# Bidirectional stage: the turned context is loaded, two steps move to ScalarE, small products go into column groups

**Trace summary.** The page is one execution under the profiler, slowest core; times in us unless marked ns, Lnnn a source line. Parts: engine busy times, 40 slices in busy tenths (PEclk is TensorE's granted clock), DMA queues, the critical chain, the costliest instruction groups (busy, mean ns, idle before and its releaser), DMA issues. The chain is left out here.

```text
span 854.4 us, 14448 instructions
## 1 busy us (share of the span) xinstructions
PE 679.3 (80%) x5145; PEld 482.6 (56%) x5145; DVE 459.2 (54%) x1313; ACT 314.7 (37%) x701; POOL 317.6 (37%) x407
## 2 busy tenths in 40 slices
PE   6999988999999701279999999348999999991692
PEld 3656645555555400236666665237888888871571
DVE  5655566777777367522111110035777887752582
ACT  2334327777777522232222222044344444210120
POOL 4101013333333220234444422343444666534175
PEclk9999999999999955579999999755999999986697
DMA  8469814665661185243545432361123311011672
GB/s 264 156 139 227 176 54 94 135 130 130 127 127 53 51 226 7 74 139 72 132 84 121 85 60 25 61 198 50 54 71 100 99 44 53 33 47 62 204 254 73
DMA packets 99134, 91.68 MB, mean 107 GB/s; under 512 B 21702, under 2 KB 95049, under 8 KB 99060
## 3 DMA queue, kind: packets, MB, share of 16 engines
q1 hardware_dynamic: 89848, 74.31, 34.5%
q0 software_dynamic: 9216, 16.46, 8.7%
HBM read 52.94 MB, written 38.05 MB: 106 GB/s over the span
## 5 line engine op out<-in xcount | busy, mean ns | idle before, releaser
L608 ACT ACTIVATE probs<-pb,b_key_cols 128x512 f32<-128x512 f32 x128 | 92.7, 779 | 16.5 <-PE pb L778 16.5
L1303 POOL DMA_INDIRECT scratch_resid<-y,s_idx x32 | 50.4, 1574 | 91.9 <-DVE y L1352 91.9
L476 DVE TENSOR_REDUCE neg_max<-pb 128x4 f32<-128x512 f32 x128 | 81.7, 680 | 3.0 <-PE pb L758 3.0
L1423 PE MATMUL pd<-w_dn,mid 128*128 128x256 f32 x320 | 73.3, 384 | 0.0
L1400 PE MATMUL pd<-gT,w_up 128*128 128x512 f32 x160 | 72.3, 608 | 0.9 <-DVE gT L1334 0.9
L1370 ACT ACTIVATE mid<-pd,b_up 128x512 f32<-128x512 f32 x40 | 27.5, 687 | 113.1 <-PE pd L1400 113.0
L1423 PEld LDWEIGHTS pd<-w_dn,mid 128*128 128x128 f32 x320 | 59.5, 190 | 12.7 <-issue 5.3
L1294 POOL DMA_INDIRECT rows<-scratch_rows,s_idx x32 | 31.1, 971 | 62.4 <-POOLq L49 50.1
L1352 DVE TENSOR_SCALAR y<-pd,gate 128x256 f32<-128x256 f32 x32 | 15.5, 484 | 68.7 <-PE pd L1423 61.9
L1400 PEld LDWEIGHTS pd<-gT,w_up 128*128 128x128 f32 x160 | 31.1, 195 | 37.5 <-issue 37.1
L357 POOL CAST nm_parts<-neg_max 128x16 bf16<-128x16 f32 x32 | 6.3, 196 | 122.0 <-DVE neg_max L476 122.0
(11 more groups left out here) (320 smaller groups left out, 1520.1 us busy)
## 6 DMA issues: line engine op xcount, KB each, us to landing
qs<-scratch_qparts SPq DMA_DIRECT2D x48, 128.0 KB, 4.5
ks<-scratch_kparts SPq DMA_DIRECT2D x48, 128.0 KB
w_dn<-in_W_down SPq DMA_DIRECT2D x8, 640.0 KB
scratch_slots<-s_zero SPq DMA_DIRECT2D x1, 4160.0 KB, 15.7
g_rows<-scratch_slots SPq DMA_DIRECT2D x8, 520.0 KB, 4.9
c_in<-in_ctx SPq DMA_DIRECT2D x8, 512.0 KB, 6.3
s_x<-in_x SPq DMA_DIRECT2D x8, 512.0 KB, 7.1
scratch_resid<-s_x SPq DMA_DIRECT2D x16, 256.0 KB, 3.1
```

Of the source, the lines that this page charges most:

```text
L476: V.tensor_reduce(neg_max[:, h:h + 4], ps_s[b][:].rearrange("p (h k) -> p h k", h=4), AX.X, ALU.max, negate=True).then_inc(max_s, 1)
L608: A.activation(probs[2 * u + b][:], ps_st[b][:].rearrange("p (h q) -> p h q", h=4), ACT.Exp, bias=key_cols[:, 1, t:t + 1], scale=key_cols[ ...
L1303: pool.indirect_dma_start(out=T["resid"], out_offset=bass.IndirectOffsetOnAxis(ap=S["idx"][:, e, c:c + 1], axis=0), in_=y[e % 2][:, c, :], ...
L1423: ins = nc.tensor.matmul(here(c), mid[e % 2][m][:, c * P:(c + 1) * P], w_dn[e % 2][:, m, :], start=False, stop=(m == MT - 2))
```

**Old kernel.**

| | us |
|---|---|
| median of 3 runs | 858.76 |
| lowest, highest | 855.48, 861.85 |
| profiled execution: own time, span | 856.13, 854.4 |
| PE busy | 679.3 (80%) |
| DVE busy | 459.2 (54%) |
| ACT busy | 314.7 (37%) |
| POOL busy | 317.6 (37%) |

**Reference program.**

```python
def _L1_xattn_ref(encoder_hc, decoder_hq, w_sim, b_sim, W_qv, b_qv):
    # encoder_hc = layernorm(x), decoder_hq = ctx_1024; both (32, 128, 256)
    w1, w2, w3 = (w_sim[:d], w_sim[d:2 * d], w_sim[2 * d:])
    Sim = (encoder_hc @ w1)[:, :, None] + (decoder_hq @ w2)[:, None, :] \
        + jnp.einsum('bid,bjd->bij', encoder_hc * w3, decoder_hq) + b_sim[0]
    A = jax.nn.softmax(Sim, axis=2)
    hq_hat = jnp.einsum('bij,bjd->bid', A, decoder_hq)
    Batt = jax.nn.softmax(jnp.max(Sim, axis=2), axis=1)
    hc_bar = jnp.einsum('bi,bid->bd', Batt, encoder_hc)[:, None, :]
    hc_hat = jnp.broadcast_to(hc_bar, encoder_hc.shape)
    feats = jnp.concatenate([encoder_hc, hq_hat, encoder_hc * hq_hat, encoder_hc * hc_hat], axis=-1)
    return feats @ W_qv + b_qv

x = x + tanh(g_xattn[0]) * _L0_xattn_ref(layernorm(x), ctx_1024, ctx_1024, mask, ...)   # 16 heads
x = x + tanh(g_ffn[0]) * _L0_ffn_ref(layernorm(x), ...)                                 # expert choice, 8 experts
x = x + tanh(g_xattn[1]) * _L1_xattn_ref(layernorm(x), ctx_1024, ...)                   # above
x = x + tanh(g_ffn[1]) * _L1_ffn_ref(layernorm(x), wg, W, b)                            # first choice, 8 experts
```

**Patch.** The first stage stores its turned context (4 MB of f32) to a scratch tensor, and the bidirectional stage loads it instead of turning the context again. The weighing of the turned encoder and the division of the softmax go from VectorE to ScalarE. The product with `w1` leaves GpSimd and ScalarE: it is accumulated on TensorE together with the row maxima. The logits and the context mean are formed in column groups of 32 (`SLOTW`) with the small operand stationary, and transposed back. Every engine's loop has a new order. PSUM banks are shared differently. The cut diff:

```diff
+            def store_turned(q):
+                sp.wait_ge(ct_s, 2 * q + 2)
+                sp.dma_start(T["ctxT"].rearrange("(h p) t -> p h t", p=P)[:, :, q * QT:(q + 1) * QT], cT[q % 2][:]).then_inc(cT_out[q % 2], 16)
 
...
+                store_turned(q)
...
             sp.wait_ge(x1_out, 16 * TILES)
+            for i in range(2):
...
-        ps_e, ps_c, ps_s, ps_o, ps_m = ps[0:2], ps[2:4], ps[4], ps[5:7], ps[7]
-        ps_x3, ps_hq, ps_cnt = ps_e, ps_c, ps_o[1]
+        ps_e, ps_hq, ps_s, ps_o, ps_m = ps[0:2], ps[2:4], ps[4], ps[5:7], ps[7]
+        ps_x3, ps_lgT, ps_lg, ps_cnt = ps_hq, ps_e[0][:, 0:P], ps_e[1][:, 0:P], ps_m
+        ps_v, ps_batt, ps_hc, ps_hcT = ps_m[:, 0:P], ps_m[:, P:2 * P], ps_m[:, 2 * P:], ps_m[:, 0:2 * P]
...
+            def load_cT(q):
+                if q >= 2:
+                    sp.wait_ge(sim_ps, q - 1)
+                sp.dma_start(cT[q % 2][:], cT_t[:, :, q * QT:(q + 1) * QT]).then_inc(cT_in[q % 2], 16)
...
-                    pool.wait_ge(enc_s, QUAD * (u + 1))
-                    if u >= 1:
-                        pool.wait_ge(s1_s, QUAD * u)
-                    G.tensor_tensor(prod[:], enc[u % 2][:], over_d(w1_row[:]), ALU.mult).then_inc(prod_s, 1)
                 if is_quad(s + 2):
                     inverse_deviation(s + 2)
...
             def row_max(q):
                 dve.wait_ge(sim_ps, q + 1)
                 V.tensor_reduce(neg_max[q % 2][:], ps_s[:].rearrange("p (t j) -> p t j", t=QUAD), AX.X, ALU.max, negate=True).then_inc(max_s, 1)
-                dve.wait_ge(s1_s, QUAD * (q + 1))
                 dve.wait_ge(max_s, q + 1)
-                V.scalar_tensor_tensor(v[:], s1[q % 2][:], b_sim[:], neg_max[q % 2][:], ALU.add, ALU.subtract).then_inc(v_s, 1)
+                if q >= 1:
+                    dve.wait_ge(v_ps, q)
+                V.tensor_scalar(top_wide[:], neg_max[q % 2][:].unsqueeze(2).broadcast_to([P, QUAD, SLOTW]), b_sim[:], None,
+                                ALU.subtract).then_inc(top_s, 1)
 
...
             def weights_of_keys(q):
                 dve.wait_ge(exp_s, QUAD * (q + 1))
+                if q >= 1:
+                    dve.wait_ge(an_s, QUAD * q)
                 V.reciprocal(inv[:], row_sum[q % 2][:]).then_inc(inv_s, 1)
-                dve.wait_ge(inv_s, q + 1)
-                V.tensor_tensor(a_n[:], a_w[q % 2][:], inv[:].unsqueeze(2).broadcast_to([P, QUAD, P]), ALU.mult).then_inc(an_s, 1)
 
...
             def weights_of_rows(q):
                 dve.wait_ge(vexp_s, q + 1)
                 V.reciprocal(v_inv[:], v_sum[:]).then_inc(vinv_s, 1)
-                dve.wait_ge(vinv_s, q + 1)
-                V.tensor_scalar(v_row[:], v_exp[:], v_inv[:], None, ALU.mult).then_inc(vrow_s, 1)
 
             def column_weights(q):
                 dve.wait_ge(batt_ps, q + 1)
-                V.tensor_copy(batt[:], ps_m[:, 0:QUAD]).then_inc(batt_s, 1)
+                V.tensor_copy(batt[:], ps_batt).then_inc(batt_s, 1)
+
+            def context_rows(q):
+                dve.wait_ge(hc_ps, q + 1)
+                dve.wait_ge(vinv_s, q + 1)
+                V.tensor_scalar(hc_row[:], ps_hc, v_inv[:], None, ALU.mult).then_inc(hrow_s, 1)
...
-            def weigh(q):
-                for h in range(HALVES):
-                    dve.wait_ge(encT_s, 2 * q + h + 1)
-                    V.tensor_scalar(encW[:, h, :], encT[q % 2][:, h, :], w_sim[:, 2, h:h + 1], w_sim[:, 1, h:h + 1],
-                                    ALU.mult, ALU.add).then_inc(encW_s, 1)
 
...
             for s in range(FIRST, LAST):
-                if is_quad(s):
-                    row_max(s)
-                if is_quad(s - 2):
-                    scaled_logits(s - 2)
-                if is_quad(s):
-                    weights_of_keys(s)
-                if is_quad(s):
-                    top_of_rows(s)
                 if is_quad(s - 3):
                     put(s - 3)
                 if is_quad(s):
-                    weights_of_rows(s)
-                if is_quad(s - 1):
-                    residual(s - 1, 0)
-                if is_quad(s - 2):
-                    choose(s - 2)
+                    row_max(s)
                 if is_quad(s + 2):
                     statistics(s + 2)
                 if s == -2:
-                    dve.wait_ge(w_s, 80)
+                    dve.wait_ge(w_s, 64)
+                    V.tensor_copy(w1_wide[:], w_sim[:, 0, :].unsqueeze(2).broadcast_to([P, HALVES, SLOTW])).then_inc(mid_s, 1)
                     dve.wait_ge(mid_ps, 1)
                     for h in range(HALVES):
-                        V.scalar_tensor_tensor(wg_mid[:, h, :], ps_m[:, 0:E], -1.0 / D, wg[:, h, :], ALU.mult, ALU.add).then_inc(mid_s, 1)
+                        V.scalar_tensor_tensor(wg_wide[:, h, 0:E], ps_m[:, 0:E], -1.0 / D, wg[:, h, :], ALU.mult, ALU.add).then_inc(mid_s, 1)
+                if is_quad(s):
+                    weights_of_keys(s)
+                    top_of_rows(s)
+                if is_quad(s + 2):
+                    shifts(s + 2)
                 if is_quad(s - 1):
-                    residual(s - 1, 1)
+                    residual(s - 1, 0)
                 if is_quad(s):
+                    weights_of_rows(s)
                     column_weights(s)
-                if is_quad(s - 1):
-                    moments_of_result(s - 1)
+                if is_quad(s - 2):
+                    scaled_logits(s - 2)
+                    choose(s - 2)
                 if s == 0:
                     dve.wait_ge(wf_s, 16)
                 if is_quad(s):
+                    context_rows(s)
                     context_columns(s)
                     fold(s, 0)
                     fold(s, 1)
-                if is_quad(s + 1):
-                    weigh(s + 1)
+                if is_quad(s - 1):
+                    residual(s - 1, 1)
+                    moments_of_result(s - 1)
                 if is_quad(s):
                     fold(s, 2)
                     fold(s, 3)
-                if is_quad(s + 2):
-                    shifts(s + 2)
...
             for s in range(FIRST, LAST):
+                u = s - 2
+                if is_quad(s):
+                    act.wait_ge(max_s, s + 1)
+                    if s >= 2:
+                        act.wait_ge(an_s, QUAD * (s - 1))
+                    for t in range(QUAD):
+                        A.activation(a_w[s % 2][:, t, :], ps_s[:, t * P:(t + 1) * P], ACT.Exp, bias=neg_max[s % 2][:, t:t + 1],
+                                     accum_out=row_sum[s % 2][:, t:t + 1]).then_inc(exp_s, 1)
+                if is_quad(u):
+                    act.wait_ge(x3_ps, u + 1)
+                    if u >= 1:
+                        act.wait_ge(lgT_ps, u)
+                    for h in range(HALVES):
+                        A.activation(x3T[:, h, :], ps_x3[h][:], ACT.Copy).then_inc(x3T_s, 1)
+                if is_quad(s):
+                    act.wait_ge(inv_s, s + 1)
+                    if s >= 1:
+                        act.wait_ge(at_ps, s)
+                    for t in range(QUAD):
+                        A.activation(a_n[:, t, :], a_w[s % 2][:, t, :], ACT.Copy, scale=inv[:, t:t + 1]).then_inc(an_s, 1)
                 if is_quad(s + 1):
                     normalise(s + 1)
                 if is_quad(s):
-                    act.wait_ge(max_s, s + 1)
-                    if s >= 2:
-                        act.wait_ge(an_s, s - 1)
-                    for t in range(QUAD):
-                        A.activation(a_w[s % 2][:, t, :], ps_s[:, t * P:(t + 1) * P], ACT.Exp, bias=neg_max[s % 2][:, t:t + 1],
-                                     accum_out=row_sum[s % 2][:, t:t + 1]).then_inc(exp_s, 1)
-                if is_quad(s - 2):
-                    act.wait_ge(sub_s, s - 1)
-                    A.activation(prob[:], prob[:], ACT.Exp).then_inc(pexp_s, 1)
-                if is_quad(s):
                     act.wait_ge(vtop_s, s + 1)
-                    A.activation(v_exp[:], ps_m[0:QUAD, 0:P], ACT.Exp, bias=v_top[:], accum_out=v_sum[:]).then_inc(vexp_s, 1)
-                u = s + 1
+                    if s >= 1:
+                        act.wait_ge(batt_ps, s)
+                    A.activation(v_exp[:], ps_v, ACT.Exp, bias=v_top[:], accum_out=v_sum[:]).then_inc(vexp_s, 1)
                 if is_quad(u):
-                    act.wait_ge(prod_s, u + 1)
-                    if u >= 2:
-                        act.wait_ge(v_s, u - 1)
-                    for t in range(QUAD):
-                        A.activation(prod[:, t, :], prod[:, t, :], ACT.Copy, accum_out=s1[u % 2][:, t:t + 1]).then_inc(s1_s, 1)
+                    act.wait_ge(lgT_ps, u + 1)
+                    if u >= 1:
+                        act.wait_ge(lg_ps, u)
+                    A.activation(lgT[:], ps_lgT, ACT.Copy).then_inc(lgT_s, 1)
                 if is_quad(s):
                     act.wait_ge(at_ps, s + 1)
+                    if s >= 1:
+                        act.wait_ge(hq_ps, s)
```

(165 more changed lines are left out.)

43 lines of the change are left out of this document (22 added, 21 removed).

**Forecast.** It took TensorE to bind the bidirectional stage. With the period kept near 22.5 us, 4 us gained at the start, and 1 us each lost to store and end, it predicted 856 us from 859, range 841 to 868.

**After the run.** About level: a run takes 0.35% more time than it did.

| | before | after |
|---|---|---|
| median of 42 runs each, us | 859.11 | 862.39 |
| lowest, highest | 854.96, 861.85 | 858.37, 865.29 |
| profiled execution: own time, span | 856.13, 854.4 | 863.40, 861.6 |
| PE busy, us | 679.3 | 670.5 |
| DVE busy, us | 459.2 | 446.1 |

The ratio after to before is 1.0035, 95% interval 1.0025 to 1.0046: slower by about 3 us, a small loss that is clear of the noise. Busy time went down on TensorE and VectorE, and the kernel still became slower.

A forecast was written before the change was run, and what follows sets the result against it.

The forecast's parts named there:

- TensorE saves 2 us of work per group: Bidirectional stage, per group of four tiles: about 4.6 us removed from TensorE, 2.6 us added; 16 us over eight groups.
- 3 to 4 us of new waiting per group, less about 1 us now: Bidirectional stage: 7.5 to 8 us from last output to the maxima's result, against 6 us of TensorE work as cover.
- So the period stays near 22.5: Bidirectional stage: spacing of the row maxima per group stays near 22.5 us, new waiting using up TensorE's saving.
- The way to the other side that the prediction named: Waits reach 5 us, period 24 us, first-stage loads delayed: kernel 870 us; slower by over 1% had chance 0.19.
- The start gains 4 us: Start of the bidirectional stage, under the low clock: missing transposes and context products give 4 us.
- The store costs 1 us, the end 1 us: First stage: 1 us allowed for storing 4 MB more; end: 1 us for the longer chain.

**Why the prediction was wrong.**

The prediction was a gain of 3 us, from 859 to 856 (its terms, as listed, come to 857); the kernel lost 3 us. The time lies inside the stated range, but by luck: the steady part was missed by 15.7 us one way, and the start and the end together by about 10 the other.

- **The main cause of the measured outcome: the new order makes TensorE wait once or twice per group for VectorE's row maxima and what hangs on them, and the long waits are followed by a stretch at half clock.** Between 600 and 750 us its waits rose from 7.2 to 24.8 us and its mean clock fell from 1.00 to 0.91, and a group of four tiles took 26.2 us instead of 23.1. With the order alone changed so that the long waits went, and all the rest of the change kept, the clock there was 0.99, a group took 21.0 us, and the kernel took 825.8 us, a ratio of 0.961 to the kernel before against 1.0035. Between the profiled executions of these two orders lie 34.7 us: 22 of TensorE's idle time, and 12.6 by which the same products ran slower.

- **TensorE saves 2 us of work per group: right, but only at full clock.** In the kernel with the waits out, 94.4 us of 100 are busy in the steady part, so a period of 21.0 us holds about 19.8 us of work; in the kernel before, 142.8 of 150 and 23.1 give 22.0. In the kernel after, 125.2 of 150 and 26.2 give 21.9: there the saving had gone into slower products.

- **3 to 4 us of new waiting per group, less about 1 us now: nearly right in size.** 24.8 us over 5.7 groups (150 us at 26.2 each) are 4.3 us a group, against 1.1 before, so 3.2 more. Of the path it had the operations right, and that they end at the maxima: from the last output product's end to the start of the maxima passed 7.9 us in the group at 682 to 692 us, 8.6 to their result, where 7.5 to 8 were estimated. But it had the head of the path wrong. It held the second residual back by the output product placed last on TensorE. From 610 to 740 us that residual never waited for it: the product had ended 1.3 us before in every group. VectorE works without a gap from the arrival of the turned context mean to the maxima, 10.5 us in that group, with folds ahead of the residual.

- **"So the period stays near 22.5": this step failed.** It started low, since the period before was 23.1, and it took waits and work at one clock. Two microseconds saved and 3.2 lost would make the period 1.2 us longer, 24.3; it was 26.2. The missing 1.9 us are near what the slower clock takes: work per group was 21.9 us where the same work took 19.8 with the waits out. The output products, 48 records to a group, took 290 ns each between 600 and 740 us instead of 260, 1.4 us a group, and the products of the maxima and the logits ran slower too. That this term is real, and large, was shown by filling the wait with transposes nobody reads: the clock went from 0.91 to 0.98 and the kernel became about 10 us faster, though TensorE had 120 products more to do. The Trainium skill, TensorE: Matmul & The Clock Gate, section "What's actually happening", says that the throttled state is the default and that activity releases it; the trace agrees, with four output records in 2.08 us right after waits of 3.2 and 0.9 us, and in 1.03 us five microseconds later. The kernel before showed the price of both levels, 0.57 at the start of the stage and 1.00 in its middle, and the sum used the low one only at the start. The way to the other side that the prediction named, waits of 5 us and a period of 24, was nearer the truth than its forecast; the start and the end, which gained 13.3 us together, and a first stage whose cost could not be measured kept the kernel from the 870 us that went with it.

- **The start gains 4 us: right in sign, too small.** To the third maxima it gained 9.8 us. The first product of the similarity no longer stands behind the context's transposes, two copies and VectorE's weighing (from the first turning of the input to that product 3.5 us instead of 6.9; first statistics to first maxima 13.9 us instead of 19.5), and the clock from 570 to 600 us was 0.78 instead of 0.57. How this divides among the parts of the change was not tried.

- **The store costs 1 us, the end 1 us: the one not measurable, the other wrong in sign.** With the store alone added to the kernel before the ratio was 0.9991 (0.9966 to 1.0016). From the eighth maxima to the first load of the last stage the kernel after took 3.5 us less.

- **Overlooked in the chain on VectorE: GpSimd.** In that group, two of VectorE's fold instructions beside GpSimd's elementwise product took 2.9 us, where four beside GpSimd operations of only four elements a row took 1.7. A 128x32 operation of the slot arithmetic took 1.92 us beside GpSimd's bias addition; the same instruction took 0.19 at 768 us, with GpSimd idle. The Trainium skill, SBUF — State Buffer, section "Who interferes with whom", says that a VectorE instruction with two SBUF inputs contends with a GpSimd instruction that reads SBUF; these rows agree. About 3 us of the chain's 7.9 us are of this sort, an estimate from these rows, and that is as long as the wait for the maxima itself (3.2 us). No run here moved the GpSimd work, so what it is worth is open. With the waits out the slot operation still took 2.3 us in the median, and TensorE waited only 1.7 us in the whole stage for the divided weights that come behind it.

- **Why a wait was hard to get rid of.** Moving the maxima alone ahead took the wait for them from 22.3 to 2.4 us and gave only some 6 us, since the reciprocals then stood behind the folds and two other waits of 24 us together came up, with the clock at 0.92. Only when these went too did the clock come back, and with it about 30 us (0.9965 to 0.9613). The two profiled executions lie 27.2 us apart: 15.8 of TensorE's idle time and 11.4 of its products, 10.6 of these in the output products (110.0 to 99.4 us).

**What to carry to other kernels.**

Where TensorE binds and is nearly always busy, work taken off it can be worth nothing, as here, until the other engines' orders have been laid out against the shorter period. Follow, for one period, what each engine still has to do between its last input and the result that TensorE needs next, and put the operations that others wait for ahead of those that nobody waits for yet. Price a wait of a few microseconds per period not only by its length but by the slower products behind it, and if a wait cannot be removed, try harmless products in it.

**What the runs showed of the hardware.**

Waits of 3.2 and then 0.9 to 1.3 us, once in a group of about 26 us, were followed by output products at the lower level of TensorE's clock in all five groups that had them between 600 and 750 us (up to 2.08 us for four records against 1.03). With waits of 1.2 to 2.5 and then 1.4 to 1.7 us in their place it was the same in four groups (1.92 us). After a single wait of 1.6 us, and after a pair of 0.8 and 1.7 us, the records took 1.13 and 1.04 us, so no drop was seen. With the wait filled, waits of 1.0 and 1.3 us were left in five groups; behind them the clock dropped in one (1.97 us) and not in the four others. With 20 products whose result nobody reads in the wait, the granted clock of the same stretch went from 0.91 to 0.98 and the kernel became about 10 us faster. The kernel before, with no wait over 1.0 us there, stood at 1.00.

A product of 128 rows and one column cost nearly as much as one of 128 columns: 48 records of one column took 5.5 us for three groups of tiles (245 ns each), 24 transposes of 128 columns 3.1 us (272 ns each). Turned round, with the small operand stationary in column groups of 32, the same context mean took 1.9 us in 24 records.

The five kernels that store the turned context in the first stage each showed a granted clock of 0.51 to 0.66 from 130 to 140 us in their one profile; the kernel before showed 1.00 in its own. The times do not tell the store alone from the kernel before (0.9991, 0.9966 to 1.0016), so no cause is claimed.
